# The part ahead of the first product of K, rebuilt on three engines, with the token sums as small products on TensorE

## The edit

Loads are issued in another order and from two queues. TensorE adds up the tokens itself: for each batch, 16 products with a 128x128 piece of x as the stationary operand and an indicator of 8 columns as the moving one, 64 in all, which give the block sums already transposed. TensorE also collects x + beta, and later the scaled layernorm, in PSUM. The softmax runs on all partitions at once, and proj comes out on all partitions from one group of products. The modulation products are turned round: ada_w is now stationary in 128x128 pieces and the condition moves with 4 columns, 16 products for each of the six parts. Four parts run ahead of the first X, the two gates behind the first K and Q. The first layernorms go in halves over VectorE, GpSimd and ScalarE; ScalarE makes the high parts of the first K and Q weights. The first V tile and the splits of V and out_w move later, and K and Q of head 0 are interleaved by k.

```diff
...
@@ -72,7 +72,7 @@
     steps = x(0, 0)
     for n in range(HG):
         steps += [("K", n), ("Q", n)]
-        steps += v(n) + (x(0, 1) if n == HG - 1 else [])
+        steps += [[], v(0), v(1), v(2) + v(3) + x(0, 1)][n]
         steps += s(n)
...
-        ada_buf = [ada_raw[:, n] for n in range(4)] + [Wo_sb, WkT]
+        ada_buf = [ada_raw[:, 0], ada_raw[:, 1], Wk_sb, ada_raw[:, 2], ada_raw[:, 3], Wo_sb]
+        first_raw = [raw, raw2, raw2, raw2]
...
+            def load_first(mat, view):
+                sp.dma_start(first_raw[mat][:, :, :], view).then_inc(first_loaded[mat], 16)
+
+            def load_ada(c):
+                sp.dma_start(ada_buf[c][:, :, :], ada_v[c]).then_inc(adaw_loaded[c], 16)
+
             for b in range(B):
                 sp.dma_start(acc[:, tiles(b), :], rows(x, b)).then_inc(x_loaded[b], 16)
-            sp.dma_start(Wk_sb[:, :, :], Wk.rearrange("(r p) h -> p r h", p=P)).then_inc(wk_loaded, 16)
-            sp.dma_start(x4[0:32, 0, :], bcast(rms_w, 32)).then_inc(rq_loaded, 16)
-            sp.dma_start(x4[0:32, 1, :], bcast(cond[1], 32)).then_inc(rq_loaded, 16)
+                if b == 1:
+                    sp.dma_start(Wk_sb[:, :, :], Wk.rearrange("(r p) h -> p r h", p=P)).then_inc(wk_loaded, 16)
             sp.dma_start(Wo_sb[:, :, :], Wo.rearrange("(r p) h -> p r h", p=P)).then_inc(wo_loaded, 16)
...
+            sp.dma_start(wide[:, 0, :], bcast(gamma, P)).then_inc(gamma_loaded, 16)
+            load_first(MK, qkv_v[MK][0])
+            load_first(MQ, qkv_v[MQ][0])
+            for c in (0, 1, 3, 4):
+                load_ada(c)
             sp.wait_ge(proj_sb, 1)
             sp.dma_start(proj_mid, proj_rows).then_inc(proj_stored, 16)
             sp.wait_ge(proj_stored, 16)
             load_proj(1)
...
+            sp.wait_ge(raw_free, 1)
+            load_first(MV, qkv_v[MV][0])
+            sp.wait_ge(wT_psum, 2 * KT)
+            for c in (2, 5):
+                load_ada(c)
+            sp.dma_start(wide[:, 1, :], bcast(beta, P)).then_inc(beta_loaded, 16)
...
+            def first_lows(mat, pieces):
+
+                for q in pieces:
+                    at = piece(mat, q)
+                    pool.wait_ge(first_hi, (4 if mat == MQ else 0) + q + 1)
+                    nc.gpsimd.tensor_tensor(at(W[:, mat, LO]), at(first_raw[mat]), f(at(W[:, mat, HI])),
+                                            ALU.subtract).then_inc(w_ready[mat], 1)
...
+
+            def half_inverse_std(call):
+
+                h = slice(2 * (call % 2), 2 * (call % 2) + 2)
+                pool.wait_ge(var_half, call + 1)
+                nc.gpsimd.tensor_scalar(rstd[:, h], mean_var[:, h, 1], 1.0, EPS, ALU.mult, ALU.add).then_inc(half_eps, 1)
+                pool.wait_ge(half_eps, call + 1)
+                nc.gpsimd.tensor_tensor(rstd[:, h], rstd[:, h], minus_half[:, h], ALU.pow).then_inc(rstd_half, 1)
+                if call > 1:
...
-            split_pieces(MV, MV, 0, range(0, 3))
-
+            pool.wait_ge(keys_sq, 1)
+            nc.gpsimd.tensor_scalar(small[:, 1:2], small[:, 0:1], 1.0 / D, EPS, ALU.mult, ALU.add).then_inc(keys_mean, 1)
             pool.wait_ge(keys_mean, 1)
             nc.gpsimd.tensor_tensor(small[:, 3:4], small[:, 1:2], minus_half[0:32, 0:1], ALU.pow).then_inc(keys_rms, 1)
-            split_pieces(MV, MV, 0, range(3, 4))
-            split_pieces(MK, MK, 1, src=raw2)
-            split_pieces(MQ, MQ, 2, range(0, 1), scale=SCALE)
-            pool.wait_ge(affine_loaded, 32)
-            add_beta(0)
-            inverse_std(0)
-            split_pieces(MQ, MQ, 2, range(1, 4), scale=SCALE)
-            inverse_std(1)
+            first_lows(MK, range(4))
+            first_lows(MQ, range(2))
+            half_inverse_std(0)
+            first_lows(MQ, range(2, 4))
+            half_inverse_std(1)
+            half_inverse_std(2)
+            half_inverse_std(3)
             add_proj(1)
+            split_pieces(MV, MV, 2, src=raw2)
             add_beta(1)
-            split_pieces(MO, MO, 3, src=raw2)
...
+            def turned_weight(m, k):
+                act.wait_ge(wT_psum, KT * m + k + 1)
+                nc.scalar.copy((WkT, WoT)[m][:, k, :], ps_m[:, k % 2, :]).then_inc(wT_sb, 1)
+
+            for k in range(KT):
+                turned_weight(0, k)
+            act.wait_ge(pro_keys, 1)
+            nc.scalar.activation(x4[0:32, 3, :], ps_m[0:32, 3, :], ACT.Square,
                                  accum_out=small[:, 0:1]).then_inc(keys_sq, 1)
+            for k in range(KT):
+                turned_weight(1, k)
...
+            nc.scalar.activation(soft[:, 32:64], soft[:, 32:64], ACT.Exp).then_inc(score_exp, 1)
+            for mat in (MK, MQ):
+                act.wait_ge(first_loaded[mat], 16)
+                for q in range(4):
+                    at = piece(mat, q)
+                    src = at(first_raw[mat])
+                    if mat == MQ:
+                        nc.scalar.activation(src, src, ACT.Identity, scale=SCALE).then_inc(first_scaled, 1)
+                        act.wait_ge(first_scaled, q + 1)
+                    nc.scalar.copy(at(W[:, mat, HI]), src).then_inc(first_hi, 1)
             act.wait_ge(proj_psum, 1)
...
+            for i in range(TT):
+                act.wait_ge(z_centred, i + 1)
+                act.wait_ge(rstd_half, i // 2 + 1)
+                nc.scalar.activation(x4[:, i, :], x4[:, i, :], ACT.Identity, scale=rstd[:, i:i + 1]).then_inc(u_done, 1)
+
+            def first_hat(i):
+                act.wait_ge(shift_half, i // 2 + 1)
+                nc.scalar.activation(x4[:, i, :], ps_s[:, i, :], ACT.Identity, bias=shift[:, i:i + 1],
+                                     scale=rstd[:, i:i + 1]).then_inc(hat_act, 1)
+
+            def keep(i):
+                if i == TT - 1:
+                    act.wait_ge(x_sum, TT)
+                nc.scalar.copy(acc[:, i, :], ps_s[:, i, :]).then_inc(x_copied, 1)
+
+            for i in range(2):
+                first_hat(i)
+            for i in range(2):
+                keep(i)
+            first_hat(2)
...
-            v.tensor_copy(condT[:, :, :], ps_m[:, 1, 0:16].rearrange("p (k b) -> p k b", b=B)).then_inc(pro_condT, 1)
-            for b in range(B):
-                dve.wait_ge(x_loaded[b], 16)
-                v.tensor_reduce(raw2[:, b, :], acc[:, tiles(b), :].rearrange("p i d -> p d i"), axis=AX_X,
-                                op=ALU.add).then_inc(token_sums, 1)
-            dve.wait_ge(pro_blocks, 1)
-            v.tensor_copy(blocks[:, :], ps_m[0:32, 2, :]).then_inc(pro_blocks_sb, 1)
-            dve.wait_ge(pro_blocksT, 1)
-            v.tensor_copy(blocksT[:, :, :], ps_m[:, 3, 0:128].rearrange("p (k n) -> p k n", n=32)) \
-                .then_inc(pro_blocksT_sb, 1)
...
             dve.wait_ge(rq_loaded, 32)
             link(v.tensor_tensor(x4[0:32, 1, :], x4[0:32, 1, :], x4[0:32, 0, :], ALU.mult))
+            dve.wait_ge(pro_blocksT, 1)
+            v.tensor_copy(blocksT[:, :, :], pro[:, 128:256].rearrange("p (k n) -> p k n", n=32)) \
+                .then_inc(pro_blocksT_sb, 1)
             dve.wait_ge(pro_keys, 1)
...
+            v.tensor_scalar(score_bc[:, :], ones[:, :], small[:, 2:3], small[:, 3:4],
+                            ALU.mult, ALU.mult).then_inc(score_col, 1)
+
+            dve.wait_ge(score_psum, 1)
...
+            link(v.tensor_tensor(weighted[:, :, :], blocksT[:, :, :],
+                                 soft[:, 32:64].unsqueeze(1).to_broadcast([P, KT, 32]), ALU.mult))
+            link(v.tensor_reduce(att, weighted[:, :, :].rearrange("p k (b n) -> p k b n", n=NBLK), axis=AX_X, op=ALU.add))
+            link(v.reduce_sum(soft[:, 4:8], expd, axis=AX_X))
+            link(v.reciprocal(soft[:, 8:12], soft[:, 4:8]))
+            v.tensor_scalar(att_bc, att[:, :, 0:1].to_broadcast([P, KT, P]), soft[:, 8:9], None,
+                            ALU.mult).then_inc(att_ready, 1)
+            v.tensor_tensor(att_rows, att, soft[:, 8:12].unsqueeze(1).to_broadcast([P, KT, B]),
+                            ALU.mult).then_inc(att_ready, 1)
...
+            dve.wait_ge(proj_bc, 1)
+            for i in range(TT):
+                if i:
+                    dve.wait_ge(z_centred, i)
+                link(v.tensor_tensor(pro_z, acc[:, i, :], ps_m[:, 3, :], ALU.add))
+                half_moments(pro_z, i)
+                if i == 0:
+                    dve.wait_ge(gamma_loaded, 16)
+                if i % 2:
+                    dve.wait_ge(var_half, i // 2 + 1)
+                v.scalar_tensor_tensor(out=x4[:, i, :], in0=pro_z, scalar=mean_var[:, i, 0:1], in1=wide[:, 0, :],
+                                       op0=ALU.subtract, op1=ALU.mult).then_inc(z_centred, 1)
+            for i in range(TT):
+                dve.wait_ge(x_sum, i + 1)
+                half_moments(ps_s[:, i, :], i)
+                if i == 1:
+                    dve.wait_ge(ada_psum, 4)
+                    for half in range(2):
+                        ada_columns(half)
```

(233 more changed lines are left out.)

242 lines of the change are left out of this document (93 added, 149 removed).

## The program it belongs to

```python
# x: 4 batches x 512 tokens x 512; c (cond): 4 x 512; one layer of each kind
blocks = x.reshape(4, 8, 64, 512).sum(axis=2)                # sums over 64 tokens
keys   = blocks @ Wk.T
keys   = keys / sqrt(mean(keys**2, -1) + 1e-6) * rms_weight
attn   = softmax(keys @ c[1], over the 8 blocks)
proj   = (attn-weighted sum of blocks) @ Wo.T                # one row of 512 per batch
z      = x + proj
x      = x + layernorm(z) * gamma + beta                     # then added to x

shift1, scale1, gate1, shift2, scale2, gate2 = split(c @ ada_w + ada_b)
x1  = layernorm(x) * (1 + scale1) + shift1
qkv = x1 @ qkv_w + qkv_b                                     # 16 heads of 128
out = softmax(q k^T / sqrt(128)) v
y   = x + gate1 * (out @ out_w + out_b)
x2  = layernorm(y) * (1 + scale2) + shift2
y   = y + gate2 * (gelu(x2 @ ffn_w1 + ffn_b1) @ ffn_w2 + ffn_b2)
result = x + y
```

## Baseline

| | us |
|---|---|
| median of 3 runs | 1508.78 (1508.68 to 1510.34) |
| the profiled execution | 1508.12 |
| its span in the trace | 1506.4 |
| busy: PE / PEld | 1462.9 / 1182.7 |
| busy: DVE / ACT / POOL | 842.6 / 619.8 / 872.0 |

### Profiler output for the unedited kernel

One profiled execution on the slowest core, in us unless ns is written; L12 is line 12 of the kernel. 1 busy time (PEld: TensorE's weight loads), 2 busy tenths in 40 slices (PEclk: granted clock), 3 DMA queues, 4 the chain that ended last, 5 costly groups with the idle time before them and its releaser, 6 DMA issues.

```text
span 1506.4 us, 17955 instructions
## 1 busy us (share of the span) xinstructions
PE 1462.9 (97%) x6414; PEld 1182.7 (79%) x6414; DVE 842.6 (56%) x1476; ACT 619.8 (41%) x1251; POOL 872.0 (58%) x903
## 2 busy tenths in 40 slices
PE   4799999999999999999999999999999999999998
PEld 1277888887888888888888888888887888888886
DVE  5667766546464554646455464668753276642225
ACT  1046656535353443635345262534634222422121
POOL 2876978468392557838345783745667455642300
PEclk9999999999999999999999999999999999999999
DMA  8457746577653735656373575748472424151002
GB/s 323 150 148 202 247 113 214 143 242 196 203 178 126 243 112 180 202 190 204 123 231 122 170 228 165 228 136 258 120 207 100 112 80 158 50 189 46 11 0 56
DMA packets 211322, 241.33 MB, mean 160 GB/s; under 512 B 11537, under 2 KB 142673, under 8 KB 208665
## 3 DMA queue, kind: packets, MB, share of 16 engines
q1 hardware_dynamic: 174368, 173.06, 37.3%
q10 hardware_dynamic: 36864, 67.13, 13.5%
HBM read 152.00 MB, written 88.14 MB: 159 GB/s over the span
## 4 chain that ended last, share of the span: by engine, by line
PE 83%; DVE 5%; POOL 5%; ACT 3%; issue 2%; DMA 1%; ACTq 1%; SPq 0%; DVEq 0%; POOLq 0%
PE ps_m L1270 60%; PE ps_s L1270 21%; POOL probT L770 2%; DVE raw L987 1%; POOL prob L764 1%; DVE stats L1039 1%; DMA raw<-x_mid 1%; ACT prob L933 1%; PE ps_m L1278 1%; DVE prob L1161 1%; ACTq L890 1%; POOL W L678 1%; ACT ps_m L900 0%; POOL acc L735 0%; ACT xT L880 0%
## 5 line engine op out<-in xcount | busy, mean ns | idle before, releaser
L770 POOL TENSOR_TENSOR probT<-probT 128x512 fp32r<-128x512 f32 x256 | 324.8, 1300 | 306.1 <-ACT probT L953 305.5
L1270 PE MATMUL ps_m<-xT,W 128*128 128x512 f32 x1536 | 360.0, 390 | 0.4 <-DVE xT L1103 0.3
L1270 PEld LDWEIGHTS ps_m<-xT,W 128*128 128x128 f32 x1536 | 288.5, 188 | 61.3 <-DVE xT L1103 1.5
L882 ACT ACTIVATE QK<-ps_m,cols 128x512 fp32r<-128x512 f32 x128 | 88.0, 693 | 269.8 <-PE ps_m L1270 269.7
L764 POOL TENSOR_SCALAR prob<-prob,row_inv 128x512 f32<-128x512 f32 x256 | 173.7, 696 | 29.2 <-DVE row_inv L1156 28.4
L933 ACT ACTIVATE prob<-ps_s,neg_max 128x512 f32<-128x512 f32 x256 | 172.6, 688 | 41.2 <-DVE neg_max L1151 29.7
L1270 PE MATMUL ps_s<-QK 128*128 128x512 f32 x768 | 186.4, 391 | 3.0 <-DVE QK L1105 2.0
L1270 PE MATMUL ps_m<-probT,V 128*128 128x512 f32 x768 | 185.7, 390 | 1.6 <-POOL probT L770 1.6
L1161 DVE STREAM_TRANSPOSE prob<-prob 128x512 f32<-128x512 f32 x256 | 166.2, 687 | 25.6 <-POOL prob L764 24.8
L1105 DVE SCALAR_TENSOR_TENSOR QK<-ps_m,cols,QK 128x512 fp32r<-128x512 f32 x128 | 95.5, 747 | 151.5 <-ACT QK L882 151.4
L1270 PE MATMUL ps_m<-W,O 128*128 128x512 f32 x768 | 177.9, 390 | 1.7 <-DVE acc L1147 1.7
(11 more groups left out here) (145 smaller groups left out, 1373.4 us busy)
## 6 DMA issues: line engine op xcount, KB each, us to landing
p_mid<-prob SPq DMA_DIRECT2D x256, 256.0 KB, 5.6
probT<-p_mid ACTq DMA_DIRECT2D x256, 256.0 KB, 4.1
xT<-xT_mid SPq DMA_DIRECT2D x48, 512.0 KB, 7.1
raw<-in_L_cond_qkv_w SPq DMA_DIRECT2D x12, 1024.0 KB, 7.2
xT_mid<-xT SPq DMA_DIRECT2D x4, 2048.0 KB, 9.3
raw_w<-in_L_cond_ffn_w SPq DMA_DIRECT2D x8, 1024.0 KB, 8.1
raw<-in_L_cond_ffn_w SPq DMA_DIRECT2D x7, 1024.0 KB, 9.9
acc<-in_x SPq DMA_DIRECT2D x4, 1024.0 KB, 8.6
```

The lines of the kernel that those rows point to most:

```text
L770: nc.gpsimd.tensor_tensor(low, f(low), f(probT[:, HI, j, :]), ALU.subtract).then_inc(c_lo, 1)
L882: nc.scalar.activation(dst, bank, ACT.Identity, bias=bias).then_inc(hi_done, 1)
L1270: last = mm(out_ap, stationary(a, k), moving(c, k), start=(k == 0 and n == 0), stop=(k == last_k - 1 and n == len(PAIRS) - 1))
```

## Timing with the edit

Run time went up by 2.8%.

| | before | after |
|---|---|---|
| median, us | 1508.73 (1506.82 to 1510.34, 4 runs) | 1552.25 (1549.37 to 1552.91, 4 runs) |
| span in the trace, us | 1506.4 | 1551.2 |
| PE busy, instructions | 1462.9, 6414 | 1521.5, 6680 |

The ratio after to before is 1.0285, with a 95% interval of 1.0267 to 1.0303: slower by 43.5 us, where 1504 us was forecast.

The account below looks back on a forecast made before the run. TensorE was taken to bound the kernel from K's first product at 79.57 us. Starting it 10.5 us earlier, less 6.5 for the gates, plus about 1 for the full clock, gave about -5 us: 1504 us, range 1494 to 1530.

Parts of the forecast that it names:

- TensorE bounds the kernel from the first product of K on: From K's first product, 79.57 us before the change, to the end, TensorE was taken to set the kernel's time.
- A small product costs 0.10 us an instruction: Token sums, early modulation and gates on TensorE: 0.10 us an instruction, making 13, 13 and 6.5 us.
- The rival: Long runs of small products on TensorE drop to 1.2 GHz: up to 0.13 us more each, about 1538 us; slower overall 0.33.
- the base of 1504 us: Whole kernel after the change: predicted time of 1504 us, about 5 us less than before.
- Adding x and beta in PSUM takes about 9 us, and proj is ready at 44 us: Ahead of K on TensorE: about 9 us of additions, with proj at about 44 us, against 47.70 before.
- K starts at the full clock, worth about 1 us: At K's first products on TensorE: starting at the full clock was to save about 1 us.
- At full clock the change gains 5 us: Whole kernel: K's first product at about 69 us and the gates' cost together were to give about -5 us.
- The softmax and the halved layernorms save time: In the chain ahead of K: a shortened softmax and halved layernorms were to help K start 10.5 us earlier.
- Splits of V and out_w in the first heads may cost a little: During the first heads: splits moved onto GpSimd may cost a little more, with no size given.

## Review

### Why the prediction was wrong

The main cause is TensorE's clock. The change put 320 instructions with a full weight load and only 8 or 4 moving columns on TensorE's path, and in long runs of them the granted clock fell from 1.00 to 0.50, 2.4 to 1.2 GHz, with no idle time on the engine; the first 64 instructions ran at the low rate throughout, 0.216 us each. With 128 moving columns in the same products, the added ones zeros, and nothing else changed but where results lie, the kernel took 1523.2 us in place of 1552.25. That is 29 of the 43.5 us lost. With the products of beta in the stretch ahead of them made over 128 partitions in place of one as well, it took 1517.0 us: 35 of the 43.5.

- **TensorE bounds the kernel from the first product of K on, so only that start and what stands behind it count.** Right. The start moved from 79.57 to 113.76 us and the gates (two of the six modulation parts, 64 instructions) added 10.1 us behind it; these two make 44.3 of the 44.8 us between the spans.
- **A small product costs 0.10 us an instruction.** This step failed. It was taken from transposes at full rate (16 in 1.97 us, 8 in 0.65), and the run that followed in the kernel did not keep that rate: 0.188 us on average, 60 us in place of 32. The two gate parts show both levels with the same 32 instructions, 3.4 us at a granted clock of 1.00 and 6.5 us at 0.52. The price at full rate was nearly right, 0.106 for the gate part at full clock and 0.115 in the kernel with 128 columns; that the rate would hold was assumed.
- **The rival, that long runs of small products let the clock fall, would end at 1538 us.** This is what happened. The forecast gave all slower outcomes together a third of the chances, and its range, up to 1530 us, did not reach the rival's own time. The rival put 34 us on the low clock, and the two changes that lift the clock saved 35; but its own terms, 0.13 us on each of 320 instructions, make up to 42 us, so that the 34 came out right is in part luck. Of the 14 us that it lacks, 13 are those of the base of 1504 us that it shares with the forecast, as the next points show. The Trainium skill, "TensorE: Matmul & The Clock Gate", section "What's actually happening", says that the gate follows how busy the engine has lately been and opens under sustained work. By that rule the clock should have stayed up here; the trace disagrees, with 13 us of busy time without a gap at a granted clock of 0.50 (from 80 to 93 us), and the measurement decides.
- **Adding x and beta in PSUM takes about 9 us, and proj is ready at 44 us.** Failed too. The additions took 16 us, all at half rate: half of them are products over a single partition. Made over 128 partitions they went to full rate 3.3 us after their start, and the kernel took 1542.6 us, 9.7 less (6.6 us after it in the kernel that also had the wide products). TensorE also started only at 9.16 us, as it waited for the load of the modulation's bias, issued at 2.21 us and landed at 9.0, where the kernel before started at 3.45. Proj was ready at 71.6 us.
- **K starts at the full clock, worth about 1 us.** Failed. TensorE idled for 2.0 and 1.9 us just ahead of K, and the granted clock was 0.50 and 0.69 in the windows that follow (112 to 120 us). The first 24 instructions of K and Q took 7.9 us, against 7.3 in the kernel before and 5.6 for 24 of the same form at full clock.
- **At full clock the change gains 5 us.** Wrong as well. With the wide small products and the products of beta over 128 partitions in one kernel it took 1517.0 us, 0.43% above the kernel before (0.28% to 0.58%). K's first product started at 81.7 us and not at 69: proj came at 53.7 us, not 44, and the way from there to K took 28 us, not 25. The three groups of small products took 36 us even then, though the gain had been reckoned with 32, and the gates' 7.1 us stand where TensorE has nothing to spare.
- **The softmax and the halved layernorms save time.** Borne out in part, and not each by itself. With the token sums back on VectorE, the early modulation turned back and the products of beta over 128 partitions, K started at 69.85 us, 9.7 us earlier than before; about 5 us of that come from modulation products that overlap in that kernel and in neither of the two compared here. The gates behind K took 9.6 us, and the kernel took 1507.5 us, 0.16% below the kernel before (0.06% to 0.27%).
- **Splits of V and out_w in the first heads may cost a little.** Nothing of note shows: from 160 us on TensorE is busy 1333 us of 1340 in the kernel after and 1334 of 1340 in the kernel before.

### What to carry to other kernels

Price a product by its shape: with 128 stationary and few moving columns it costs its weight load (here the loads were busy for all 13 of 13 us) and 0.11 us an instruction at best. Putting the wide operand on the moving side and turning the small result made the kernel 19.8 us faster in four parts of the modulation, about 5 us of it because three of the parts overlapped. Before counting on a rate from a short row, ask whether a long run of the same form has been seen at it; where only narrow products are possible, widening them with zeros can be faster (29 us here). Work moved from before a bound stage to behind it, as the gates here, costs its full length.

### What the runs showed of the hardware

- Products with 4 stationary columns whose results go to different partitions can overlap: 32 instructions took 8.7 us, 0.27 us each, where 24 with their results on the same partitions took 10.46 us, 0.44 each. What lets them overlap was not taken apart.
- TensorE can lose its clock while it is busy without a gap. In 13 us of products with 4 moving columns the granted clock was 0.50, and the same products with 128 moving columns ran at 1.00 and took 0.115 us an instruction in place of 0.206.
- Products over one partition, in turn with full ones, stayed at half rate for 16 us; with full ones in their place the rate was full 3.3 us after the start in one run and 6.6 us in another.
- The granted clock read 1.00 from the start of the trace while a product of one form took 2.04 and, some microseconds later, 1.02 us. Until its first change in a trace the durations tell the rate, not the column. The Trainium skill, "TensorE: Matmul & The Clock Gate", section "Seeing it yourself", warns that trace events of the clock have been seen to be unreliable; these rows agree for the start of a trace.
